# Graph propagation on one core: the 64 rows of the last source block held twice, and shared by two destination blocks

### What does this kernel compute?

```python
row = concat(edge_index[0], loop); col = concat(edge_index[1], loop)   # edges and self loops
deg = segment_sum(ones_like(col), col, N)
norm = (rsqrt(deg)[row] * rsqrt(deg)[col])[:, None]
h = x
for _ in range(16):
    h = 0.9 * segment_sum(norm * h[row], col, N) + 0.1 * x
# layer 1, twice: agg = segment_sum((x @ W0 + b0)[edge_src], edge_dst, N), and dense products
```

### Which lines change?

The last source block needs 64 of its 128 rows. The change fills rows 64 to 127 of that block with a copy of rows 0 to 63: in the matrix (a DMA within SBUF, after a copy of the last 64 destination columns), in the input and in the degree columns. A product is split into 24 passes of 128 rows (`whole_blocks`) and one of 64 rows (`last_block`). In propagation two destination blocks run their 24 passes each, and then their two passes of 64 rows, one from the lower and one from the upper rows, into different PSUM banks. The 25th destination block runs alone. In `sage` each product runs its 24 passes and then one of 64 rows.

```diff
 # prepare, sync engine
+            sp.wait_ge(degs, 1)
+            for col in (m.degm, m.dinv):
+                sp.dma_start(col[HALF:P, NB - 1:NB], col[0:HALF, NB - 1:NB], allow_slow_non_contiguous=True).then_inc(mirrored, 16)
...
             sp.wait_ge(nodes, 16)
+            sp.dma_start(m.x[HALF:P, NB - 1, :], d.x[LAST:LAST + HALF, :]).then_inc(nodes, 16)
             sp.wait_ge(offr, 16)
+            sp.wait_ge(mirrored, 32)
+            sp.wait_ge(nodes, 32)
...
-def count_product(nc, m, parts, blk, bank, before=None):
+def whole_blocks(nc, m, parts, blk, bank, before=None):
-    for s in range(NB):
+    for s in range(NB - 1):
         if before:
             before(s)
-        mm = nc.tensor.matmul(m.ps[:, bank, 0:2 * D], m.at[:, s, blk * P:(blk + 1) * P], parts[:, s, :],
-                              start=(s == 0), stop=(s == NB - 1))
-    return mm
+        nc.tensor.matmul(m.ps[:, bank, 0:2 * D], m.at[:, s, blk * P:(blk + 1) * P], parts[:, s, :], start=(s == 0), stop=False,
+                         skip_group_check=True)
+def last_block(nc, m, parts, blk, bank, side):
+    rows = slice(side * HALF, (side + 1) * HALF)
+    return nc.tensor.matmul(m.ps[:, bank, 0:2 * D], m.at[rows, NB - 1, blk * P:(blk + 1) * P], parts[rows, NB - 1, :],
+                            start=False, stop=True, skip_group_check=True)
...
 # appnp, sync engine
+            sp.wait_ge(columns, 1)
+            sp.dma_start(m.at[HALF:P, NB - 1, :], m.at[0:HALF, NB - 1, :]).then_inc(mirrored, 16)
...
 # appnp, vector engine
-            for i in range(NB):
+            blk = m.at[:, NB - 1, LAST:NP]
+            do(nc.vector.tensor_tensor(blk, blk, m.ident16[:], ALU.add))
+            nc.vector.tensor_copy(m.at[:, :, LAST + HALF:NP], m.at[:, :, LAST:LAST + HALF]).then_inc(columns, 1)
+            for i in range(NB - 1):
...
 # appnp, tensor engine
+            pe.wait_ge(mirrored, 16)
             with pe.Fori(0, STEPS // 2) as k:
-                for r in range(2 * NB):
-                    pe.wait_ge(taken, 2 * NB * k + (r + 1))
-                    before = (lambda s: pe.wait_ge(ready, 2 * NB * k + (r + s + 1))) if r % NB == 0 else None
-                    count_product(nc, m, parts[:, r // NB], r % NB, r % NBK, before).then_inc(prod, 1)
+                for r0 in (0, NB):
+                    now = parts[:, r0 // NB]
+                    for i in range(0, NB, 2):
+                        pair = range(i, min(i + 2, NB))
+                        for j in pair:
+                            pe.wait_ge(taken, 2 * NB * k + (r0 + j + 1))
+                            before = (lambda s: pe.wait_ge(ready, 2 * NB * k + (r0 + s + 1))) if j == 0 else None
+                            whole_blocks(nc, m, now, j, (r0 + j) % NBK, before)
+                        if i == 0:
+                            pe.wait_ge(ready, 2 * NB * k + (r0 + NB))
+                        for j in pair:
+                            last_block(nc, m, now, j, (r0 + j) % NBK, j % 2).then_inc(prod, 1)
...
 # sage, tensor engine
-                        count_product(nc, m, m.parts[:, 0], i, n % 3, parts_made).then_inc(prod, 1)
+                        whole_blocks(nc, m, m.parts[:, 0], i, n % 3, parts_made)
+                        last_block(nc, m, m.parts[:, 0], i, n % 3, 0).then_inc(prod, 1)
```

More of the change, by code:

```diff
@@ L51 @@
 MB = NB + PARTS
+HALF = P // 2
+LAST = (NB - 1) * P
 STEPS, ALPHA = 16, 0.1
@@ L245, in prepare @@
         counted, moved = sem("degrees_counted"), sem("degrees_placed")
+        mirrored = sem("degrees_mirrored")
         degs, prefixed, ptrs = sem("degrees"), sem("prefixes"), sem("row_pointers")
@@ L298, in _ @@
             do(nc.vector.memset(m.padcol[:], 0.0))
-            do(nc.vector.tensor_scalar(m.padcol[:, NB - 1:NB], m.col[:], float(N - (NB - 1) * P), None, ALU.is_ge))
+            pad = m.padcol[:, NB - 1:NB]
+            do(nc.vector.tensor_scalar(pad, m.col[:], float(HALF), -float(HALF), ALU.is_ge, ALU.mult))
+            do(nc.vector.tensor_scalar(pad, pad, m.col[:], float(N - LAST), ALU.add, ALU.is_ge))
             do(nc.vector.tensor_scalar(static[:], jcol[:], float(NW), None, ALU.is_lt))
@@ L324, in _ @@
             do(nc.vector.tensor_copy(m.deg[:], m.ps[:, 1, 0:NB]))
+            do(nc.vector.tensor_copy(m.degm[:], m.ps[:, 1, 0:NB]))
             nc.vector.tensor_scalar(m.dinv[:], m.deg[:], 1.0, None, ALU.add).then_inc(m.var_ready, 1)
@@ L605, in appnp @@
         chain, mx, amx, ready = sem("l0_chain"), sem("g_max"), sem("g_max_all"), sem("g_parts")
+        columns, mirrored = sem("last_columns_mirrored"), sem("last_rows_mirrored")
         prod, taken, high = sem("l0_products"), sem("l0_product_taken"), sem("high_part")
@@ L692, in _ @@
             do(nc.vector.tensor_scalar(g0[:], g0[:], ALPHA, None, ALU.mult))
-            do(nc.vector.tensor_scalar(back[:], m.deg[:], 1.0, None, ALU.add))
+            do(nc.vector.tensor_scalar(back[:], m.degm[:], 1.0, None, ALU.add))
             do(nc.vector.tensor_tensor(back[:], back[:], m.dinv[:], ALU.mult))
@@ L929, in _ @@
                             v.wait_ge(outc, q - 1)
-                        nc.vector.scalar_tensor_tensor(term[:, q % 2, :], bias[:, layer, 1, :], m.deg[:, i - 2:i - 1],
+                        nc.vector.scalar_tensor_tensor(term[:, q % 2, :], bias[:, layer, 1, :], m.degm[:, i - 2:i - 1],
                                                        bias[:, layer, 0, :], ALU.mult, ALU.add).then_inc(biased, 1)
@@ L1696, in program @@
         m.deg, m.dinv, m.rowptr = sb("deg", [P, NB], F32), sb("dinv", [P, NB], F32), sb("rowptr", [P, NB], F32)
-        m.padcol = sb("padcol", [P, NB], F32)
+        m.padcol, m.degm = sb("padcol", [P, NB], F32), sb("degrees_mirrored", [P, NB], F32)
         m.sd, m.nt = sb("sd", [P, NB], F32), sb("nt", [P, NB], F32)
```

### Where does the old version spend its time?

The page is one execution under the profiler, slowest core; times in us unless marked ns, Lnnn a source line. Parts: engine busy times, 40 slices in busy tenths (PEclk is TensorE's granted clock), DMA queues, the critical chain, the costliest instruction groups (busy, mean ns, idle before and its releaser), DMA issues. The chain is left out here.

```text
span 2469.0 us, 56125 instructions
## 1 busy us (share of the span) xinstructions
PE 2044.9 (83%) x21375; PEld 1834.1 (74%) x21375; DVE 1634.7 (66%) x4675; ACT 867.5 (35%) x1189; POOL 1248.7 (51%) x973
## 2 busy tenths in 40 slices
PE   5294539999999999999988759959999959999972
PEld 4142219999999999999978724459898958989862
DVE  6897996555555555555746630078888857888877
ACT  0195530000000000000012100049999817999940
POOL 0370018777777877783000000027777754777763
PEclk9995559999999999999989879969999968999985
DMA  3396002232322232231000078323444423344431
GB/s 135 91 385 258 1 5 21 22 31 22 32 22 22 22 32 22 22 31 22 18 8 1 1 271 339 146 74 124 166 129 159 139 61 114 128 165 132 156 116 39
DMA packets 150940, 227.56 MB, mean 92 GB/s; under 512 B 87650, under 2 KB 109826, under 8 KB 147107
## 3 DMA queue, kind: packets, MB, share of 16 engines
q1 hardware_dynamic: 70706, 186.06, 20.8%
q0 software_dynamic: 74688, 28.51, 11.0%
q10 hardware_dynamic: 5296, 9.72, 1.3%
HBM read 123.37 MB, written 100.84 MB: 91 GB/s over the span
## 5 line engine op out<-in xcount | busy, mean ns | idle before, releaser
L587 PE MATMUL ps<-parts,at 128*128 128x192 f16 x11250 | 957.5, 248 | 51.8 <-DVEq L686 23.5
L587 PEld LDWEIGHTS ps<-parts,at 128*128 128x128 f16 x11250 | 944.6, 99 | 59.2 <-issue 53.8
L1367 POOL DMA_INDIRECT messages_c<-y_table,srci_sb x504 | 512.3, 1017 | 394.8 <-DMA y_table<-ytab 241.8
L628 POOL DMA_INDIRECT weight_matrix<-w,place x392 | 612.8, 1563 | 165.2 <-issue 96.2
L1587 PE MATMUL ps<-yparts,source_onehots_c 128*128 128x192 f16 x7000 | 615.1, 247 | 34.6 <-ACT picked_pairs_c L1407 24.7
L1587 PEld LDWEIGHTS ps<-yparts,source_onehots_c 128*128 128x128 f16 x7000 | 571.6, 98 | 62.3 <-ACT picked_pairs_c L1407 51.2
L707 DVE SCALAR_TENSOR_TENSOR t<-ps,coef,g 128x96 f32<-128x96 f32 x400 | 127.1, 318 | 279.5 <-PE ps L587 278.1
L1395 ACT ACTIVATE source_gaps_c<-sources_spread,unshift 128x1280 f16<-128x1280 f16 x216 | 295.0, 1366 | 17.7 <-ACT source_onehots_c L1398 10.5
L656 ACT ACTIVATE ea_limbs<-ea_in,ea_scale 128x392 f16<-128x392 f32 x32 | 19.9, 621 | 792.5 <-DMA ea_in<-in_eaT 767.3
L1398 ACT ACTIVATE source_onehots_c<-source_gaps_c 128x1280 f16<-128x1280 f16 x216 | 274.4, 1270 | 6.9
L1453 DVE TENSOR_SCALAR source_onehots_c<-sources_spread,shift 128x1280 f16<-128x1280 f16 x484 | 270.6, 568 | 0.3
(11 more groups left out here) (360 smaller groups left out, 1441.9 us busy)
## 6 DMA issues: line engine op xcount, KB each, us to landing
weight_matrix<-blank SPq DMA_DIRECT2D x27, 1600.0 KB
weights<-weight_matrix SPq DMA_DIRECT2D x27, 1600.0 KB, 9.7
run_max<-messages_c SPq DMA_DIRECT2D x28, 960.0 KB
ea_c<-edge_limbs SPq DMA_DIRECT2D x28, 896.0 KB
edge_limbs<-ea_limbs SPq DMA_DIRECT2D x128, 98.0 KB
run_max<-messages_c SPq DMA_DIRECT2D x28, 384.0 KB
sources_spread<-sources_by_tile ACTq DMA_DIRECT2D x28, 320.0 KB
messages_c<-y_table,srci_sb POOLq DMA_INDIRECT x504
```

The lines of the kernel that those rows point to most:

```text
L587: mm = nc.tensor.matmul(m.ps[:, bank, 0:2 * D], m.at[:, s, blk * P:(blk + 1) * P], parts[:, s, :], start=(s == 0), stop=(s == NB - 1))
L628: nc.gpsimd.indirect_dma_start(cells, bass.IndirectOffsetOnAxis(m.place[:, t:t + 1], 0), m.w[:, t:t + 1], None, compute_op=ALU.add).then_i ...
L1367: nc.gpsimd.indirect_dma_start(msg[:, k % 2, j, :], None, d.yt, bass.IndirectOffsetOnAxis(m.srci[:, k * TURN + j:k * TURN + j + 1], 0)).th ...
```

### How long did it take before?

| | us |
|---|---|
| median of 3 runs | 2471.36 (2469.14 to 2475.32) |
| the profiled execution: time / span | 2470.76 / 2469.0 |
| TensorE busy | 2044.9 (83%) |
| VectorE busy | 1634.7 (66%) |
| GpSimd busy | 1248.7 (51%) |
| ScalarE busy | 867.5 (35%) |

### Faster or slower?

New time over old: 1.0102, so slower.

The changed kernel takes 2497.73 us (median of 8 runs, 2492.36 to 2507.12) against 2473.0 us (10 runs): ratio 1.0102, 95% interval 1.0086 to 1.0118, so 25 us slower. The profiled execution took 2508.66 us with a span of 2506.9 us, 11 us over the median; durations inside a stage are therefore a safer guide than the difference of the two spans.

The account below looks back on a forecast made before the run. The prediction took TensorE to bound propagation, its passes following without waits. From 2471.4 us it took 16.0 for paired halves, added 1.0 for the copy and 4.0 for bubbles: 2460.4, say 2461 us, range 2453 to 2512.

Parts of the forecast that it names:

- What bounds the stage: TensorE, pass after pass without waits.: Propagation: TensorE busy 392.15 of 400 us, so each pass taken out shortens the span by its whole 83.4 ns.
- VectorE keeps up, and the gap at the loop's end stays.: Propagation loop: VectorE copes at 56% load with five PSUM banks; the 2 to 3 us gap stays with the instruction count.
- The saving: two halves on different rows run side by side, 192 x 83.4 ns = 16.0 us.: Propagation: twelve pairs in each of 16 steps save one pass each, 16.0 us; a lone half product in `sage` saves nothing.
- the rival that the halves run one after the other: Half passes of a pair: without running side by side, the time stays near 2472 us; chance of same time 0.20.
- For small bubbles at 258 half passes I allow 4 us, a guess.: Half passes in propagation and `sage`: small bubbles on TensorE add 4 us in all.
- A cost large enough to lose, 0.38.: Whole kernel: chance 0.38 that a cost large enough makes the changed kernel slower.
- Changes between 96 and 128 rows without a gap.: TensorE passes in the kernel before: changes between 96 and 128 rows show no gap; none to 64 rows was seen.
- The added copy and DMA, 1 us.: Ahead of the first product: the column copy lengthens VectorE's chain by about 1 us; the DMA runs behind other work.

### Why the prediction missed

The main cause: each time TensorE goes from passes of 128 rows to passes of 64 rows and back, it loses about 0.22 us, and the change does so 258 times (13 times in each of 16 steps of propagation, 50 times in `sage`). These 56 us or so outweigh the 192 passes of 0.08 us, 16 us, that it saves. That the change of height is what costs is shown: cutting one pass in 25 to 64 rows, in a kernel otherwise as before, brings the same loss.

- *What bounds the stage: TensorE, pass after pass without waits.* Right for propagation. A pair became 0.14 us longer and the lone product of a step 0.21 us; over 16 steps that is about 30 us, and propagation grew by 29. With the order of the pairs alone and full passes the kernel took 1.0006 times the time before.
- *VectorE keeps up, and the gap at the loop's end stays.* Right: the gaps between turns are 2.0 to 2.6 us, 2.2 to 2.9 before, and TensorE has no other wait in the loop. Every kernel here runs 1250 passes in a turn, so the runs do not show whether the gap goes with the count of instructions.
- *The saving: two halves on different rows run side by side, 192 x 83.4 ns = 16.0 us.* Right. Put on the same rows, the two halves hold TensorE 0.08 us longer (0.27 us against 0.19), a turn of the loop grew by 1.75 us, 14 us over eight turns, and the kernel went from 1.0102 to 1.0173 of the time before. So the rival that the halves run one after the other falls. On different rows, two halves hold TensorE about 10 ns longer than one.
- *"For small bubbles at 258 half passes I allow 4 us, a guess."* This is the step that failed: the term for the loss at the half passes was mis-sized by a factor of about 14. (The 258 are the stretches of half passes; the half passes themselves are 450.) In propagation the loss is 13 x 16 x 0.22 = 46 us; in `sage` most products take 2.83 us from start to start (1282.47 to 1285.30) where they took 2.59, so 50 of them add up to 12 us, of which 10 show in the stage's length. Part of these 10 goes with the clock: in the kernel with four destination blocks in a group, whose `sage` is the same, that stage is only 5 us longer than before the change, at a mean granted clock of 0.90 in it, as before the change, where the changed kernel has 0.87. Cutting the last pass to 64 rows in each product of the old kernel made it 85 us slower in its single run, and a turn of 50 products 10.4 us longer, 0.21 us a product. Fewer changes with the same half passes (four destination blocks in a group instead of two) brought a turn down from 111.0 to 109.15 us.
- *A cost large enough to lose, 0.38.* The changes of height do cost, and 0.38 was too little for that: measured, the way in and out again takes 0.22 us. The load of weights stands idle for 0.16 us ahead of each group of halves. What holds it back, and how much of the 0.22 us is this late load, the runs do not show; this stays open.
- *Changes between 96 and 128 rows without a gap.* The row given for it does not show that: its `128*96` is 128 rows by 96 columns. Another line of the kernel before does, ahead of the full pass that starts at 1258.47: `1258.24 0.39 PE L1007 MATMUL ps<-parts 96*128 96x96 f32 x2`. Two passes of 96 rows and the way to the full pass take 0.23 us together, which leaves no room for a gap of 0.2 us. Of 64 rows this said nothing; giving it weight was a mistake of inference.
- *The added copy and DMA, 1 us.* About right: from the end of counting to the first product it took 19.4 us instead of 18.7. The DMA landed 3.7 us after its issue, under other work.
- *Not foreseen:* counting became 7.5 us shorter (242.8 to 235.3 us from its first product to its end) although the diff does not touch it. VectorE's idle time without a visible releaser ("issue") in that stage fell from 11.8 to 5.1 us. The changed kernel and the two variants built on it (four blocks in a group, both halves on the same rows) have it; the two built on the old one (the order alone, the lone half pass) do not. What sets it was not tried.

The parts, -16 + 46 + 10 + 1 - 8 = 33 us, come from the two profiles, whose spans differ by 38 us; the rest lies ahead of counting, between propagation and `sage`, and behind `sage`, 1 to 3 us each. The medians differ by 25 us. The profiled execution of the changed kernel was 11 us longer than its median, and in which stretch is not known, so the parts can't be fitted to the medians more closely than that.

### What carries over to other kernels?

Halves of TensorE's rows on two row ranges do run together (the second adds about 0.01 us), but a change of height between passes has a price: here 0.22 us in and out, against 0.08 us saved for each pair. By these numbers mixing pays only where at least three pairs stand together between two changes, an estimate (0.22 / 0.08) that no run here tried: with two pairs together, four products still took 8.30 us, where 100 full passes take 8.24. The price was seen only where the height changes; a loop with passes of 64 rows alone was not tried either. A lone pass of 64 rows among passes of 128 is worse than a padded one: 2.27 us with it against 2.06 for 25 full passes. Measure the transition with one edited slice in the old kernel before building the data layout that the idea needs.

### What did the runs show of the hardware?

- A pass of 64 rows among passes of 128 rows costs 0.21 to 0.22 us for the way in and out, in the old order of the products as in the order of pairs; ahead of it the load of weights stood idle for 0.16 us, which it does not between passes of 128 rows.
- Two passes of 64 rows on different rows and into different PSUM banks take about 0.01 us more than one; on the same rows 0.08 us more (0.27 us to the next full pass against 0.19).
- VectorE's idle time in the long unrolled counting stage fell by about 7 us (11.8 to 5.1) with no edit in that stage, and the same way in all three kernels that hold the block twice. What sets it was not tried.
